# A gated feed-forward block beside a state-space scan: the gate by ScalarE's silu in place of tanh and a VectorE product

### What does this kernel compute?

```python
# x: (4, 4096, 2048)
# 1. state-space layer, 16 states per channel
dt = softplus(x @ Wdt + bdt) + 1e-4
b, c = x @ Wb + bb, x @ Wc + bc
state = exp(dt * A) * state + dt * b * B_base * x      # a scan over the tokens
y = sum_n(c * C_base * state) + D * x
x = layernorm(x + y)
# 2. gated feed-forward layer, weights int -> (w - 128) * scale, H = 2048, I = 8192
g = x @ Wg.T
u = x @ Wu.T
h = silu(g) * u                                        # silu(g) = g * sigmoid(g)
x = layernorm(x + h @ Wd.T)
```

### What does the change do?

The gate activation becomes silu of the scaled gate in place of tanh of half of it, the VectorE product (tanh + 1) * gate goes, and with it a semaphore and two tables of scale factors. TensorE's wait for a free gate bank and the wait ahead of `h` now look at the activation. ScalarE's silu and its exponential stand in different tables, so that a table load comes ahead of each gate and another ahead of the exponentials that follow it. `slot_cost` of a gate/up block falls from 0.75 to 0.4, so that `unit_plan` puts more of the scans beside these blocks.

```diff
 def slot_cost(t, s):
-    c = 0.75 if s < IC else 0.55
+    c = 0.4 if s < IC else 0.55
...
                             if s >= 2:
-                                te.wait_ge(s_m, t * IC + s - 1)
+                                te.wait_ge(s_th, t * IC + s - 1)
...
                     se.activation(out=th3[:, ic % 2, :], in_=psF[2 * (ic % 2)][:],
-                                  func=AF.Tanh, scale=gsh_v[:, ic:ic + 1]
+                                  func=AF.Silu, scale=gs_v[:, ic:ic + 1]
                                   ).then_inc(s_th, 1)
...
-                v = v_done(ve.tensor_scalar(out=gsh_v, in0=gs_v, scalar1=0.5, scalar2=None,
-                                            op0=ALU.mult))
...
-                ve.wait_ge(s_vself, v)
-                ve.tensor_mul(cgu_v, gsh_v, us_v)
...
-                def gated(t, ic):
-                    g = t * IC + ic
-                    ve.wait_ge(s_th, g + 1)
-                    ve.scalar_tensor_tensor(
-                        out=th3[:, ic % 2, :], in0=th3[:, ic % 2, :], scalar=1.0,
-                        in1=psF[2 * (ic % 2)][:], op0=ALU.add, op1=ALU.mult
-                    ).then_inc(s_m, 1)
-
                 def hidden(t, ic):
                     g = t * IC + ic
                     ve.wait_ge(s_pe, t * NU + ic + 1)
-                    ve.wait_ge(s_m, g + 1)
+                    ve.wait_ge(s_th, g + 1)
                     if g == 32:
                         ve.wait_ge(s_rlo, 64)
                     ve.scalar_tensor_tensor(
                         out=h3[:, ic, :], in0=psF[2 * (ic % 2) + 1][:],
-                        scalar=cgu_v[:, ic:ic + 1], in1=th3[:, ic % 2, :],
+                        scalar=us_v[:, ic:ic + 1], in1=th3[:, ic % 2, :],
                         op0=ALU.mult, op1=ALU.mult).then_inc(s_h, 1)
...
-                        if 1 <= s <= IC:
-                            gated(t, s - 1)
```

More of the change, by code:

```diff
@@ L115, in build @@
         cv_t = at("cv_t", 4416, 8, F32)
-        der_t = at("der_t", 4448, 160, F32)
+        der_t = at("der_t", 4448, 32, F32)
         O_AB = 5088
@@ L165, in build @@
         bdtC_v = der_t[:, 16:32]
-        gsh_v = der_t[:, 32:96]
-        cgu_v = der_t[:, 96:160]
         ab3 = ab_t[:].rearrange("p (m s) -> p m s", m=4)
@@ L232, in build @@
         s_no = [sem(f"s_no{i}") for i in range(3)]
-        s_g, s_pe, s_th, s_m, s_h = sem("s_g"), sem("s_pe"), sem("s_th"), sem("s_m"), sem("s_h")
+        s_g, s_pe, s_th, s_h = sem("s_g"), sem("s_pe"), sem("s_th"), sem("s_h")
         s_xl = [sem(f"s_xl{i}") for i in range(4)]
```

### Where does the old version spend its time?

How to read it: one execution, slowest core, us unless ns; L and a number is a source line. 1 busy time by engine, 2 the same in 40 slices (tenths; PEclk the granted TensorE clock), 3 DMA queues, 4 the chain that set the end, 5 groups by cost and what they waited for, 6 DMA issues and landing times.

```text
span 4147.9 us, 50793 instructions; the slowest of 8 cores (4100.7 to 4147.9 us)
## 1 busy us (share of the span) xinstructions
PE 3530.5 (85%) x15904; PEld 1572.6 (38%) x15904; DVE 2965.7 (72%) x3872; ACT 1622.4 (39%) x1939; POOL 262.2 (6%) x487
## 2 busy tenths in 40 slices
PE   5788888883988889967898998689899868999996
PEld 2334443441433334423343343233334323444442
DVE  2687888887889899657999994789999833222113
ACT  2576677676656653222333331333333311000000
POOL 1000000000000000111000001100000011000000
PEclk8899999996999999989999999899999989999998
DMA  9898988988999996656454466555445556444452
GB/s 165 193 213 200 207 206 203 219 213 254 229 235 245 233 254 213 225 169 214 157 179 157 174 215 216 169 196 170 170 165 187 197 189 200 159 152 153 160 173 93
DMA packets 166235, 800.74 MB, mean 193 GB/s; under 512 B 19792, under 2 KB 27984, under 8 KB 97744
## 3 DMA queue, kind: packets, MB, share of 16 engines
q1 hardware_dynamic: 86112, 502.81, 35.0%
q0 software_dynamic: 56816, 227.57, 27.0%
q10 hardware_dynamic: 23040, 67.12, 4.7%
HBM read 731.36 MB, written 201.33 MB: 225 GB/s over the span
## 4 chain that ended last, share of the span: by engine, by line
issue 24%; DVE 24%; DMA 23%; PE 19%; ACT 7%; DVEq 1%; POOL 1%; another core or an unknown queue 0%; ACTq 0%; SPq 0%; POOLq 0%
DVE xp_t L979 13%; PE psF L651 7%; DMA dbc<-stg 6%; PE psF L629 5%; PE psF L635 5%; DMA x1f<-nrm 4%; DMA u<-u 4%; DVE ya_t L1000 4%; ACT ab_t L741 4%; DMA out<-nrm 2%; ACT ring L726 2%; DMA nrm<-r2f 2%; PE psF L576 1%; DMA u_bf<-u 1%; DVE ya_t L1016 1%
## 5 line engine op out<-in xcount | busy, mean ns | idle before, releaser
L629 PE MATMUL psF<-x1n,ring 128*128 128x512 bf16 x4096 | 951.5, 386 | 225.5 <-ACT x1n L799 150.7
L635 PE MATMUL psF<-x1n,ring 128*128 128x512 bf16 x4096 | 942.4, 384 | 112.9 <-DVE h_t L1111 112.9
L741 ACT ACTIVATE ab_t<-dtbc,cpk_t 128x512 f32<-128x512 f32 x768 | 547.9, 720 | 1110.1 <-DVE xp_t L979 1091.6
L979 DVE TENSOR_TENSOR_SCAN xp_t<-ab_t,cpk_t,dtbc 128x512 f32<-128x512 f32 x768 | 979.7, 1276 | 0.7 <-DVE dtbc L964 0.7
L651 PE MATMUL psF<-h_t,ring 128*128 128x512 bf16 x4096 | 893.8, 382 | 13.5 <-DVE h_t L1111 13.5
L1000 DVE SCALAR_TENSOR_TENSOR ya_t<-xp_t,cpk_t,ya_t 128x512 f32<-128x512 f32 x960 | 696.3, 725 | 0.4
L629 PEld LDWEIGHTS psF<-x1n,ring 128*128 128x128 bf16 x4096 | 403.0, 99 | 743.4 <-issue 289.1
L576 PE MATMUL psF<-u_bf,wst 128*128 128x512 bf16 (+1 forms) x2400 | 540.2, 388 | 148.0 <-DVE dt L935 51.1
L635 PEld LDWEIGHTS psF<-x1n,ring 128*128 128x128 bf16 x4096 | 398.4, 99 | 628.1 <-issue 179.8
L651 PEld LDWEIGHTS psF<-h_t,ring 128*128 128x128 bf16 x4096 | 402.8, 98 | 506.7 <-issue 29.6
L979 DVE TENSOR_TENSOR_SCAN xp_t<-ab_t,w 128x768 f32<-128x768 f32 x256 | 448.1, 1751 | 203.0 <-ACT ab_t L741 199.1
(11 more groups left out here) (109 smaller groups left out, 1460.6 us busy)
## 6 DMA issues: line engine op xcount, KB each, us to landing
ring<-wc SPq DMA_DIRECT2D x341, 1024.0 KB, 5.2
ring<-wq POOLq DMA_DIRECT2D x96, 1024.0 KB, 15.8
wc<-ring SPq DMA_DIRECT2D x96, 1024.0 KB, 14.9
dbc<-stg SPq DMA_DIRECT2D x144, 256.0 KB, 11.4
dtbc<-dbc ACTq DMA_DIRECT2D x48, 768.0 KB, 7.6
wst<-wmix POOLq DMA_DIRECT2D x48, 512.0 KB, 9.7
rsp<-r_t ACTq DMA_DIRECT2D x64, 256.0 KB, 6.1
x2r<-x1f POOLq DMA_DIRECT2D x64, 256.0 KB, 4.8
```

Source lines behind the costliest of these rows:

```text
L629: mm = te.matmul(bG[:], gate_w(NP + q, 0, k), x1n3[:, k, :], start=(k == 0), stop=(k == EC - 1))
L635: mm = te.matmul(bU[:], gate_w(NP + q, 1, k), x1n3[:, k, :], start=(k == 0), stop=(k == EC - 1))
L741: se.activation(out=ab3[:, i % 4, 0:St], in_=dt_ap, func=AF.Exp, scale=A_v[:, ec * N + n:ec * N + n + 1]).then_inc(s_ab, 1)
L979: ve.tensor_tensor_scan(out=xp3[:, i % 4, 0:St], data0=ab3[:, i % 4, 0:St], data1=w_ap, initial=0.0 if t == 0 else carry[:, en:en + 1], op ...
```

### How long did it take before?

| | before |
|---|---|
| median of 3 runs, us | 4144.68 |
| the profiled execution's own time, us | 4149.41 |
| its span on the slowest core, us | 4147.9 |
| spans of the 8 cores, us | 4100.7 to 4147.9 |
| TensorE busy | 3530.5 us, 85% |
| VectorE busy | 2965.7 us, 72% |
| ScalarE busy | 1622.4 us, 39% |
| mean granted TensorE clock, slowest core | 0.939 |

### What was expected?

The prediction took VectorE to set the pace in chunks two and three and ScalarE to become the limit in the first. Its sum was 4145 - 70 + 35 = 4110 us, range 4050 to 4195.

### What happened to the run time?

New time over old: 0.9841, so faster.

The changed kernel takes 4074.45 us, the median of four runs (4071.72 to 4082.16), against 4143.68 us before. Over the runs that can be compared the ratio is 0.9841, with a 95% interval of 0.9821 to 0.986: 1.6% faster, a gain clear of noise. In some executions of such a kernel one die of the chip runs at a lower clock, for one kernel as for the other; those are left out of every comparison, which leaves few runs for some of the experiments.

A forecast was written before the change was run, and what follows sets the result against it.

The forecast's parts named there:

- Second and third stages, forecast -35 us each: Chunks two and three: removing the 682 ns product saves VectorE 44 us per chunk, cut to 35 each, 70 in all.
- Table loads hidden in these stages: Chunks two and three: two loads of 1283 ns per block, 2.57 us, fit in ScalarE's free time.
- The forecast's rival: Loads between scan and exponential, 1.28 us unhidden in 192 blocks: +246 less 131, near 4260 us; slower by over 2% 0.11.
- The forecast's block of 7.3 us: Chunks two and three: a block lasts some 7.3 us, with ScalarE busy under 3 us of it.
- three exponentials computed ahead: Chunks two and three: exponentials ready ahead cover about 6 us of VectorE's work, so the loads fit.
- First stage, forecast +35 us: First chunk: loads hardly fit beside ScalarE's weight conversion; 7% longer over some 500 us, in spite of VectorE's relief.
- it becomes the limit: First chunk: ScalarE, 64.89 plus 33 making 98 of 100 us, limits; converted units come later to TensorE and stores.
- Last stage, forecast 0: Last chunk: 64 of the 256 removed products lie where VectorE is mostly idle, so nothing is given for them.

### Why was the prediction right in its range and wrong in one term?

Forecast were 4110 us, in 4050 to 4195; measured were 4074.45 us. The gain is 69 us where 35 were forecast: the total lies in a wide range, and one term of the sum was wrong by 42 us. The main cause of the gain is that VectorE set the pace in the second and third of the four feed-forward stages and that the change took from it a product that held it for 0.60 us in each block. With the operation changed and the old share-out of the scans kept, the kernel was already at 0.9818 of the time before. Below, the gates of a stage reach from its first gate activation to its 64th, the rest from there to the next stage; their times are means over the cores.

- **Second and third stages, forecast -35 us each.** Measured -35.3 and -35.8 us. The mechanism was right, and the size came out in part by luck. The forecast took the product's 682 ns, 43.6 us a stage, and cut that to 35 for what TensorE leaves, its clock and the first blocks. From the product's start to the next instruction's are only 598 ns, 38.3 us a stage, and over nine tenths of that came back. VectorE stays 396 of 400 us busy in the steady stretch, and TensorE does 1717 matmuls there instead of 1622.
- **Table loads hidden in these stages.** Right. The forecast's rival, 1.28 us unhidden in each of 192 blocks, did not come. With tanh in the place of silu, and so without the loads, the changed kernel took 4068.73 and 4072.9 us, and its second and third gates differ by under 2 us. The forecast's block of 7.3 us is a slip: 1622 matmuls in 400 us, at 32 a block, make 7.9; nothing hangs on it. Its reason for the slack, three exponentials computed ahead, fits and was not varied. It isn't slack beside any program: with silu and the product both in, the kernel was 0.6% slower than before (1.0034 to 1.0092), and the product, at the head of its block, waited 47.7 us for the activation in the first gates against 16.6.
- **First stage, forecast +35 us.** This is the step that failed: "it becomes the limit", said of ScalarE there. ScalarE did go to 372.70 of 400 us busy, but the stage became 6.7 us shorter, not 35 longer. What set the pace of its gates was the traffic of the converted weights: the DMA engines were busy for 0.99 of the time before and after the change. That was plain in the profile before (1.01 in the row from which the forecast took ScalarE's 64.89 us). ScalarE's need, 487.0 us, fitted under the 519.8 us of the gates, and without the table loads these were no shorter, 524.5 us. With the weight loads of that stage halved they fell from 513.5 to 476.5 us for the kernel before, with VectorE then busy for 396.85 of 400 us, and from 519.8 to 493.1 us for the changed one, with ScalarE at 396.04 of 400. So ScalarE does become the limit, but only with lighter transfers: then the change costs the gates 16.6 us and the whole stage 3.2 us. With full transfers the operation alone, under the old share-out, changed the stage by 1.1 us; the 6.7 us came with the new one. That the transfers also hide what VectorE was relieved of there is argued from the same rows. Adding up each engine's own need was sound; calling the largest change in need the limit, while another resource stood at 99%, was not.
- **Last stage, forecast 0.** Measured -4 us; small, no more than the start differs without any change, and no run isolates it.
- **The new share-out.** Not a term of the sum. It moves some 15 to 19 us from the down projection's side to the gates in the second and third stages and seems to be worth some 8 us in the first; without it the kernel took 4074.78 to 4079.18 us, which over the whole kernel can't be told from the time with it.

The sum over the stages by the mean of the cores is -81.7 us, with +4.8 us in the start, where nothing changed. That is 77 us between two profiled executions, which took 4149.41 and 4073.07 us; the medians of all runs are 69 us apart.

The Trainium skill, page "ScalarE: Activation LUTs", section "What ACT_TABLE_LOAD costs", gives a load 1283 ns and adds a drain of about 1380 ns, about 2.66 us a switch. The trace agrees with the first and not with the second. ScalarE in the changed kernel, core 0 (start us, us, instruction):

```profile
2204.53 1.28 ACT L846 ACT_TABLE_LOAD   x1
2205.82 0.69 ACT L846 ACTIVATE th<-psF,cpk_t 128x512 f32<-128x512 f32 x1
2206.53 1.28 ACT L739 ACT_TABLE_LOAD   x1
2207.82 0.72 ACT L739 ACTIVATE ab_t<-dtbc,cpk_t 128x512 f32<-128x512 f32 x1
```

From silu's start to the exponential's are 2.00 us, of which silu is 0.69 and the load 1.28: about 0.03 us is left beside them, and no drain of 1.38. The measurement decides. The same page, section "Table sets: the hidden batching unit", has the rule to batch calls by table set. Here two switches in each of 192 blocks cost no stretch more than 2 us, as ScalarE was not the limit.

### What carries over to other kernels?

In this kernel, work moved from the engine that set the pace to one with slack came back nearly in full, even though the other engine paid some four times as much for it: 0.60 us of VectorE were bought with 2.57 us of ScalarE a block. Size such a term by the distance from the instruction's start to the next one's start, not by its duration: here 598 ns and not 682. Before the price is put down as a loss, look in the same row for what already stands at 99%. Here it was the transfers: under them neither ScalarE's 164 us of table loads nor the relief of VectorE moved the first stage by more than 7 us. And ask where the consumer of a slower producer stands in its engine's order, at the head of its block or after half of it. The same loads cost 0.6% with a consumer at the head still there; that the place is the reason was not tested by itself.

### What did the runs show of the hardware?

In the changed kernel a table load took 1283 ns every time, also where the DMA engines were 0.99 busy. In a row of back-to-back instructions about 0.03 us stood beside it. A VectorE operation of 128x512 f32 that lasts 682 ns let the scan behind it start 598 ns after its own start (median of 192 on one core).

In the first gates, in the stretch from 1100 to 1500 us, halving the loads of 43 weight units moved the granted clock of TensorE from 0.94 to 0.99 in the kernel before and from 0.96 to 0.99 in the changed one. TensorE had less idle time there: 31.4 us instead of 57.4, and 37.9 instead of 52.2. Why the granted clock followed was not tested.
